# Cosine tiles without table switches, longer runs in the stores, and attention scores packed into the two halves of TensorE's array

## The chip, the cores and the metric

One core of a Trainium2 chip runs the whole program. TensorE (PE) multiplies matrices, VectorE (DVE), ScalarE (ACT) and GpSimd (POOL) work on tiles, SyncE (SP) and in places ACT issue the transfers (DMA). The metric is the device time of one execution in microseconds (us). The kernel before takes 2154.93 us, the median of 3 runs (2151.66 to 2157.36).

## The reference, cut to what matters

`x` is 2048 tokens of width 256, `adj` a sparse 2048 x 2048 adjacency. Four layers add to `x`, and the change touches the first and the fourth:

```
Wh = h @ W.T
sim = Wh @ Wh.T / (norms * norms.T + EPS)
alpha = softmax(where(mask, sim, -inf), axis=1)
x = x + alpha @ Wh                                    # first layer, h = layernorm(x)
...
q = concat([q_c, rope(q_r)]); k = concat([k_c, rope(k_r)])      # 8 heads, 64 + 32 wide
attn = softmax(einsum('bhqd,bhkd->bhqk', q, k) * scale, axis=-1)
o = einsum('bhqk,bhkd->bhqd', attn, v)                # fourth layer, then @ w_o + residual, and 16 experts
```

In the fourth layer c_q, c_kv and k_r are narrow projections of the normalised tokens, from which the heads are made; all heads share the 32 rotary rows of k.

## The kernel before

Everything is computed in fp32 by pairs of f16: a number is its high part plus a low part, and a product takes three matmuls (high x high, low x high, high x low; `matmul3`, L326). A tile is 128 keys by 512 queries in one PSUM bank; T = 16 tiles make a group (all keys for 512 queries), G = 4 groups make all queries. Each engine has its own instruction stream, and semaphores order them; nothing is moved by a scheduler, the order is that of the code.

**Cosine** (`cosine_attention`, L494). A loop over the groups, each with 16 tiles. Per tile PE makes `dots` (6 matmuls), ACT makes the reciprocal of the product of norms by exp(-ln(..)) (`logarithms`, `inverse`), DVE multiplies (`similarity`), ACT takes the exponential (`expo`), DVE masks by the adjacency (`mask`), ACT copies to f16 (`high`), DVE subtracts (`low`), and six tiles later PE sums (`weigh`, 12 matmuls). Ln and Exp stand in batches of eight tiles, with a load of ACT's function table at either change. At a group's end DVE divides and adds to x (`add`), and PE's next group of sums waits for all of that.

**Weights** (`split_weights`, L124). Loaded, scaled by the norm's weights on DVE, then split (high by ACT, low by DVE).

**Heads** (`heads_from_latents`, L1598). Projects the latents to queries, keys and values. Heads 0 and 1 go into SBUF (`qk`, `v`), heads 2 to 7 to DRAM (`qk_dram`, `v_dram`), from which the attention loads them. `qk` holds for each head Q_HI, K_HI, Q_LO, K_LO as 96 rows each. The values lie as [token, head, 130], so a head is stored in runs of 260 bytes. SP issues 72 stores.

**Attention** (`attention`, L1760). 8 heads x 4 groups x 16 tiles = 512 tiles. Per tile PE makes three score matmuls of 97 or 96 rows (`scores`; row 97 of Q_HI holds the negated maxima of the queries, that of K_HI ones, so that the maximum is subtracted in the product), one `look_ahead` (a probe of high x high, 24 tiles ahead, in which DVE finds the maxima) and twelve value matmuls of the tile LAG = 5 earlier (`weigh`). ACT takes the exponential twice, in f32 and in f16; the low part is subtracted by POOL, for each third tile by DVE (`by_dve`, L1788). After tile TURN of each group PE transposes the next group's maxima (`turn`), DVE rounds them (`round_row`), and SP moves them into the row of `qk` by a DMA (L1984). Scores and turns share four banks in turn (`place`, `user`). ACT issues three loads for the head after next at tile 8 of a head (`load_head_high`, `load_head_rest`). SP also loads the experts' weights for the last stage, one part after each of the first 12 rows (`load_experts`, L2087).

Of the kernel before, what the change touches and what calls it, by code (L numbers as in the profile page):

```python
# [35 lines left out]
Q_HI, K_HI, Q_LO, K_LO = range(4)  # L36
ATT_SCALE = 1.0 / float(QK) ** 0.5
# [86 lines left out]
def split_weights(nc, prefix, items, together=None):  # L124


    with ExitStack() as ctx:
# [20 lines left out]

        @block.vector
        def _(dve):  # L150
            steps = s_steps = 0
            for i, (src, sc, hi, lo) in enumerate(items):
                dve.wait_ge(loaded[i], 16 if sc is None else 32)
                if sc is not None:
                    if sc.shape[1] == 1:
                        last = dve.tensor_scalar(raw[i][:, :, :], raw[i][:, :, :], scale[i][:, 0:1], None, ALU.mult)
                    else:
                        for k in range(src.shape[1]):
                            last = dve.tensor_scalar(raw[i][:, k, :], raw[i][:, k, :], scale[i][:, k:k + 1], None, ALU.mult)
                    last.then_inc(scaled, 1)  # L160
                else:
                    dve.engine_nop().then_inc(scaled, 1)
# [43 lines left out]
def normalize_and_turn(nc, prefix, ident, src, width, kind, xT_hi, xT_lo, tok=None, tok_hi=None, tok_lo=None, together=None):  # L206
# [4 lines left out]
    with ExitStack() as ctx:  # L211
# [89 lines left out]
        def _(act):  # L301
            if kind:
                act.wait_ge(var_done, 1)
                act.activation(std[:, :], var[:, :], ACT.Sqrt).then_inc(std_done, 1)
# [189 lines left out]
def cosine_attention(nc, x, wh_hi, wh_lo, whT_hi, whT_lo, norm_row, norm_col, adjT, h_slots):  # L494


    NB, LAG, RB, BATCH = 8, 6, 4, T // 2
    with ExitStack() as ctx:
        s = Scope(nc, ctx, "cos_")
        log_den = s.sb("log_den", [P, T, GN])  # L500
        eps = s.sb("eps", [P, 1])
        rec = [s.sb(f"rec{i}", [P, GN]) for i in range(RB)]
        sim = [s.sb(f"sim{i}", [P, GN]) for i in range(2)]
        ex = [s.sb(f"ex{i}", [P, GN]) for i in range(2)]
        em = [s.sb(f"em{i}", [P, GN]) for i in range(2)]
# [5 lines left out]
        dots = [s.ps(f"dots{i}", [P, GN]) for i in range(4)]  # L511
# [14 lines left out]
        def _(pe):  # L526
            def scores(g, c):
                u = T * g + c
                if past(u, 4):
                    pe.wait_ge(sim_done, u - 3)  # L530
                for k in range(KD):
                    cc, gg = slice(c * P, (c + 1) * P), ds(g * GN, GN)
                    last = matmul3(pe, dots[c % 4][:, :], whT_hi[:, k, cc], whT_lo[:, k, cc],
# [3 lines left out]
            def weigh(g, c):  # L537
                u = T * g + c
                pe.wait_ge(lo_done, u + 1)
                if c == 0 and past(g, 1):  # L540
                    pe.wait_ge(added, TG * g)
                for q in range(TG):
                    qq = slice(q * P, (q + 1) * P)
                    pe.matmul(out[q][:, 0:D + 1], lhsT=e_hi[c % NB][:, qq], rhs=wh_hi[:, c, 0:D + 1], start=c == 0, stop=False)
                    pe.matmul(out[q][:, 0:D], lhsT=e_hi[c % NB][:, qq], rhs=wh_lo[:, c, :], start=False, stop=False)
                    last = pe.matmul(out[q][:, 0:D + 1], lhsT=e_lo[c % NB][:, qq], rhs=wh_hi[:, c, 0:D + 1], start=False, stop=c == T - 1)
                last.then_inc(out_done, 1)

            def group(g, _):
                for c in range(T):  # L550
                    scores(g, c)
                    if c >= LAG:
                        weigh(g, c - LAG)
                    elif past(g, 1):
                        weigh(g - 1, T - LAG + c)

            each(pe, G, 1, group)
            for c in range(T - LAG, T):
                weigh(G - 1, c)

        @block.scalar
        def _(act):
            def logarithms(g, first):


                for c in range(first, first + BATCH):
                    act.activation(log_den[:, c, :], norm_row[:, ds(g * GN, GN)], ACT.Ln, scale=norm_col[:, c:c + 1],
                                   bias=eps[:, :]).then_inc(log_done, 1)

            def inverse(g, c):  # L570
                u = T * g + c
                if past(u, RB):
                    act.wait_ge(sim_done, u - RB + 1)
                act.wait_ge(log_done, u + 1)
                act.activation(rec[c % RB][:, :], log_den[:, c, :], ACT.Exp, scale=-1.0).then_inc(rec_done, 1)

            def expo(g, c):
                u = T * g + c
                act.wait_ge(sim_done, u + 1)
                if past(u, 2):  # L580
                    act.wait_ge(em_done, u - 1)
                act.activation(ex[c % 2][:, :], sim[c % 2][:, :], ACT.Exp).then_inc(ex_done, 1)

            def high(g, c):
                u = T * g + c
                act.wait_ge(em_done, u + 1)
                if past(u, NB):
                    act.wait_ge(out_done, u - NB + 1)
                act.activation(e_hi[c % NB][:, :], em[c % 2][:, :], ACT.Copy).then_inc(hi_done, 1)

            def lagged(g, c, lag, do):

# [1746 lines left out]
```

## Time and profile before

| | us |
|---|---|
| median of 3 runs | 2154.93 |
| profiled execution | 2158.62 |
| its span | 2156.9 |
| PE busy | 1761.1 (82%) |
| DVE busy | 1413.6 (66%) |
| ACT busy | 1225.6 (57%) |
| POOL busy | 516.7 (24%) |
| cosine stage, first score to last sum | 129.36 to 339.8 |
| heads' stores | 1027 to 1107 |
| attention, first score to last value matmul | 1123.8 to 1760.4 |

A share of busy time is a mean over stages that have different limits; each stage is read by itself, by the busy times in its own stretch, by the order and the starts of its instructions, and by what ends the waits there. PE's instructions are pipelined: a matmul's length is not its cost, the distance between two starts is.

### The profile page before, as it was taken

What the parts mean: (1) busy time and instruction counts of PE and PEld (TensorE: products, weight loads), DVE (VectorE), ACT (ScalarE), POOL (GpSimd) and SP (SyncE); (2) the same over time, 40 slices, a digit from 0 to 9 for tenths busy, and PEclk for the clock granted to TensorE, in tenths of its full rate; (3) what the DMA queues carried; (4) which work ended last, traced back from release to release, by engine and by line L of the source; (5) the groups of instructions that cost most, each with busy time, mean ns of one, the idle gap of its engine ahead of it and who ended that gap; (6) DMA issues with size and microseconds to landing.
All of it is one profiled execution on the core that took longest, in us unless ns stands there. A gap on an engine that the chain in (4) does not pass through costs nothing. (4 is left out here: it accounts for less than half of the span.)

```text
span 2156.9 us, 44081 instructions
## 1 busy us (share of the span) xinstructions
PE 1761.1 (82%) x15589; PEld 1119.3 (52%) x15589; DVE 1413.6 (66%) x2766; ACT 1225.6 (57%) x2245; POOL 516.7 (24%) x487
## 2 busy tenths in 40 slices
PE   5478885458888865958649999999999986599997
PEld 4235553247777712824216666666666654355554
DVE  5546557437777697566447777777777744687886
ACT  3388884046556462034318888888888871333332
POOL 0000000410000060002306666666666640000000
PEclk9689996579999996969859999999999986699998
DMA  8030000346665320030960212101101000000001
GB/s 350 5 112 1 0 0 1 108 150 207 215 209 195 117 76 17 1 75 1 197 135 24 62 43 63 41 5 38 41 15 28 2 2 1 0 0 0 0 0 39
DMA packets 104699, 138.98 MB, mean 64 GB/s; under 512 B 34984, under 2 KB 87280, under 8 KB 101104
## 3 DMA queue, kind: packets, MB, share of 16 engines
q1 hardware_dynamic: 99280, 116.09, 17.8%
q10 hardware_dynamic: 2208, 12.63, 2.2%
q0 software_dynamic: 3072, 8.39, 1.2%
q8 instruction: 88, 1.44, 0.3%
q14 instruction: 51, 0.42, 0.1%
HBM read 101.77 MB, written 30.98 MB: 62 GB/s over the span
## 5 line engine op out<-in xcount | busy, mean ns | idle before, releaser
L1929 POOL TENSOR_TENSOR att_p_lo<-att_prob,att_p_hi 128x512 f16<-128x512 f32 x342 | 394.6, 1155 | 292.9 <-ACT att_p_hi L1905 281.7
L1943 DVE TENSOR_REDUCE att_part<-att_probe 128x1 f32<-128x512 f32 x488 | 336.8, 690 | 172.2 <-PE att_probe L1840 172.2
L1904 ACT ACTIVATE att_prob<-att_score 128x512 f32<-128x512 f32 x342 | 204.6, 598 | 64.4 <-PE att_score L1832 26.8
L1859 PE MATMUL att_out<-a1m_v,att_p_hi 128*128 128x65 f16 x2048 | 238.6, 193 | 0.6 <-POOL att_p_lo L1929 0.6
L1861 PE MATMUL att_out<-a1m_v,att_p_lo 128*128 128x65 f16 x2048 | 238.0, 194 | 0.0
L1860 PE MATMUL att_out<-a1m_v,att_p_hi 128*128 128x64 f16 x2048 | 236.6, 191 | 0.0
L1859 PEld LDWEIGHTS att_out<-a1m_v,att_p_hi 128*128 128x128 f16 x2048 | 192.0, 97 | 61.9 <-POOL att_p_lo L1929 0.9
L1860 PEld LDWEIGHTS att_out<-a1m_v,att_p_hi 128*128 128x128 f16 x2048 | 189.9, 97 | 57.1
L1905 ACT ACTIVATE att_p_hi<-att_score 128x512 f16<-128x512 f32 x342 | 203.2, 594 | 0.0
L1830 PE MATMUL att_score<-a1m_qk 97*128 97x512 f16 x512 | 195.3, 381 | 4.4 <-DMA a1m_qk<-att_rows 4.4
L1831 PE MATMUL att_score<-a1m_qk 96*128 96x512 f16 x512 | 194.7, 380 | 0.0
L1832 PE MATMUL att_score<-a1m_qk 96*128 96x512 f16 x512 | 193.6, 378 | 0.0
L1861 PEld LDWEIGHTS att_out<-a1m_v,att_p_lo 128*128 128x128 f16 x2048 | 188.3, 96 | 0.0
L1840 PE MATMUL att_probe<-a1m_qk 96*128 96x512 f16 x488 | 184.7, 379 | 0.0
L1060 ACT ACTIVATE e_act<-e_up,e_b 128x256 f32<-128x256 f32 x184 | 75.3, 493 | 119.0 <-PE e_up L330 119.0
L1972 DVE TENSOR_TENSOR att_p_lo<-att_score,att_p_hi 128x512 f16<-128x512 f32 x170 | 115.8, 681 | 17.3 <-ACT att_score L1899 17.3
L2187 ACT ACTIVATE e_hid_hi<-e_mixed 128x512 f16<-128x512 f32 x68 | 42.8, 630 | 135.4 <-DVE e_mixed L2218 135.4
L328 PE MATMUL e_up<-m_hT_hi,m_w_hi 128*128 128x512 f16 x272 | 104.1, 383 | 18.5 <-DVE m_w_lo L2196 18.5
L328 PE MATMUL e_up<-e_hT,e_w_hi 128*128 128x256 f16 x368 | 103.0, 280 | 18.4 <-DVE e_w_lo L1084 18.0
L1898 ACT ACTIVATE att_p_hi<-att_score 128x512 f16<-128x512 f32 x170 | 101.9, 599 | 24.8 <-PE att_score L1832 6.0
L2207 DVE SCALAR_TENSOR_TENSOR l_res<-e_down,m_comb,l_res 128x256 f32<-128x256 f32 x272 | 112.3, 476 | 0.0
L329 PE MATMUL e_up<-m_hT_lo,m_w_hi 128*128 128x512 f16 x272 | 104.1, 383 | 0.0
(460 smaller groups left out, 4563.7 us busy)
## 6 DMA issues: line engine op xcount, KB each, us to landing
e_raw<-in_L_ffn_W SPq DMA_DIRECT2D x46, 1024.0 KB, 5.9
adj_raw<-in_adj SPq DMA_DIRECT2D x16, 1024.0 KB, 6.4
a1m_qk<-qk_dram ACTq DMA_DIRECT2D x12, 768.0 KB, 7.4
qk_dram<-a1h_part SPq DMA_DIRECT2D x24, 256.0 KB, 5.2
h_slots<-cos_zeros SPq DMA_DIRECT2D x23, 256.0 KB, 3.3
e_rows<-h_slots SPq DMA_DIRECT2D x23, 256.0 KB, 5.1
y_slots<-e_y SPq DMA_DIRECT2D x23, 256.0 KB, 2.2
v_dram<-l_raw SPq DMA_DIRECT2D x6, 520.0 KB, 10.4
```

The costliest lines, as they stand in the source:

```text
L328: pe.matmul(out, lhsT=a_hi, rhs=b_hi, start=first, stop=False)
L1830: pe.matmul(bank[:, :], lhsT=keys[0:QK + 1, K_HI, cc], rhs=keys[0:QK + 1, Q_HI, gg], start=True, stop=False)
L1831: pe.matmul(bank[:, :], lhsT=keys[0:QK, K_HI, cc], rhs=keys[0:QK, Q_LO, gg], start=False, stop=False)
L1832: pe.matmul(bank[:, :], lhsT=keys[0:QK, K_LO, cc], rhs=keys[0:QK, Q_HI, gg], start=False, stop=True).then_inc(scored, 1)
L1840: pe.matmul(bank[:, :], lhsT=keys[0:QK, Q_HI, t * P:(t + 1) * P], rhs=keys[0:QK, K_HI, gg], start=True, stop=True).then_inc(probed, 1)
L1859: pe.matmul(sums, lhsT=hi, rhs=v_hi_one, start=c == 0 and q == 0, stop=False, skip_group_check=True)
L1860: pe.matmul(out[b][:, q, 0:UP], lhsT=hi, rhs=v_lo, start=False, stop=False, skip_group_check=True)
L1861: last = pe.matmul(sums, lhsT=lo, rhs=v_hi_one, start=False, stop=c == T - 1, skip_group_check=True)
L1904: act.activation(prob[i % PB][:, :], bank[:, :], ACT.Exp).then_inc(prob_done, 1)
L1905: act.activation(p_hi[b][:, :], bank[:, :], ACT.Exp).then_inc(hi_done, 1)
L1929: pool.tensor_tensor(p_lo[m % NB][:, :], prob[i % PB][:, :], p_hi[m % NB][:, :], ALU.subtract).then_inc(pool_low, 1)
L1943: dve.tensor_reduce(part[r // T % 2][:, r % T // G, r % G:r % G + 1], bank[:, :], AXF, ALU.max).then_inc(reduced, 1)
```

## The change

Cosine: the loop is written out over 64 tiles. ACT loads one table set that holds both Ln and Exp; `sim` and its exponential are made in place in the PSUM bank of `dots`; the copy to f16 and the subtraction go to POOL; `add` does its four parts one after another and PE waits for each by itself. `split_weights`: the scaling goes from DVE to POOL. At nine places ACT's table is loaded ahead of the block's first wait. Heads: the values lie as [head, token, 130]; the rotary rows of the keys are stored first; `qk` of each head is packed into QA, KA, QB, KB of 128 rows, so that a score is QA x KA, QB x KB and an end of 33 rows (32 rotary rows of Q_HI and K_LO, and the row of maxima). Attention: a pair of tiles makes its four matmuls of 128 rows, and then two ends in the two halves of the array (rows 0 to 32 and 64 to 96). The scores have four banks, probes and turns two others; LAG, FIN and TURN grow by one; the row of maxima goes to two places; a head is loaded by 17 DMAs on SP's queue. The core of the diff:

```diff
+        @block.gpsimd
+        def _(pool):
+            for i, (src, sc, hi, lo) in enumerate(items):
+                pool.wait_ge(loaded[i], 16 if sc is None else 32)
+                if sc is None:
+                    pool.engine_nop().then_inc(scaled, 1)
+                    continue
+                if sc.shape[1] == 1:
+                    last = pool.tensor_scalar(raw[i][:, :, :], raw[i][:, :, :], scale[i][:, 0:1], None, ALU.mult)
+                else:
+                    for k in range(src.shape[1]):
+                        last = pool.tensor_scalar(raw[i][:, k, :], raw[i][:, k, :], scale[i][:, k:k + 1], None, ALU.mult)
+                last.then_inc(scaled, 1)
...
-    NB, LAG, RB, BATCH = 8, 6, 4, T // 2
+    NB, LAG, DB, RB, EB, AHEAD = 8, 6, 4, 4, 4, 2
+    TILES = G * T
...
+                    if c == 0 and g:
+                        pe.wait_ge(added, TG * (g - 1) + q + 1)
...
+                act.activation(dots[u % DB][:, :], dots[u % DB][:, :], ACT.Exp).then_inc(ex_done, 1)
+
+            act.preload_act_table_set("natural_log_exp_and_others")
             act.wait_ge(eps_set, 1)
-            logarithms(0, 0)
-            each(act, G, 1, group)
-            for c in range(T - 2, T):
-                expo(G - 1, c)
-                high(G - 1, c - 1)
-            high(G - 1, T - 1)
+            for u in range(AHEAD):
+                logarithm(u)
+                inverse(u)
+            for u in range(TILES):
+                if u + AHEAD < TILES:
+                    logarithm(u + AHEAD)
+                expo(u)
+                if u + AHEAD < TILES:
+                    inverse(u + AHEAD)
...
+        @block.gpsimd
+        def _(pool):
+            for u in range(TILES):
+                pool.wait_ge(em_done, u + 1)
+                if u >= NB:
+                    pool.wait_ge(out_done, u - NB + 1)
+                pool.tensor_copy(e_hi[u % NB][:, :], em[u % EB][:, :]).then_inc(hi_done, 1)
+                pool.wait_ge(hi_done, u + 1)
+                pool.tensor_tensor(e_lo[u % NB][:, :], em[u % EB][:, :], e_hi[u % NB][:, :], ALU.subtract).then_inc(lo_done, 1)
...
+                dve.tensor_tensor(dots[u % DB][:, :], dots[u % DB][:, :], rec[u % RB][:, :], ALU.mult).then_inc(sim_done, 1)
...
+            for h in range(HEADS):
+                for n, part in ((K_HI, krT[0]), (K_LO, krT[1])):
+                    store_rotary(h, n, part[0:ROPE, :], kr_stored)
...
+                sp.dma_start(v[i][:, :, :] if i < 2 else v_dram[i], V[:, i, :, :]).then_inc(v_stored, 16)
...
+def packed(h, n, lo, hi):
+
+    flat, rope = {Q_HI: ((0, 64, QA, 0), (0, 64, QB, 64)), Q_LO: ((0, 32, QA, 96), (32, 64, QB, 0)),
+                  K_HI: ((0, 64, KA, 0), (0, 32, KA, 96), (32, 64, KB, 0)), K_LO: ((0, 64, KB, 64),)}, {
+                  Q_HI: ((64, 96, QA, 64),), Q_LO: ((64, 96, QB, 32),), K_HI: ((64, 96, KA, 64), (64, 96, KB, 32)), K_LO: ()}
+    return [(b, at, a, z) for a, z, b, at in flat[n] + rope[n] if lo <= a and z <= hi]
+
+
+def load_ends(eng, h, ends, qk_dram, loaded):
+    for b, n in ((0, Q_HI), (1, K_LO)):
+        for at in (0, 64):
+            eng.dma_start(ends[b][at:at + ROPE, :], qk_dram[h, UP:QK, n, :]).then_inc(loaded, 16)
+
+
+def load_head(eng, h, qk, v, qk_dram, v_dram, loaded):
+    for n in (Q_HI, K_HI, Q_LO, K_LO):
+        for b, at, a, z in packed(h, n, 0, QK):
+            eng.dma_start(qk[at:at + z - a, b, :], qk_dram[h, a:z, n, :]).then_inc(loaded, 16)
     eng.dma_start(v[:, :, :], v_dram[h]).then_inc(loaded, 16)
 
 
+HEAD_LOADS = 13
...
+    NB, PB, SB, LAG, FIN, LEAD, TURN = 8, 4, 4, 6, 8, 24, 11
...
+            def wait_for_score(m):
+                if m < SB:
+                    pe.wait_ge(reduced, LEAD - SB + m + 1)
+                elif by_dve(m - SB):
+                    pe.wait_ge(dve_low, dve_lows(m - SB))
                 else:
-                    pe.wait_ge(hi_done, i + 1)
+                    pe.wait_ge(hi_done, m - SB + 1)
...
-                wait_for_bank(place(m))
-                bank, keys = score[place(m) % SB], qk[h % 2]
-                cc, gg = slice(c * P, (c + 1) * P), slice(g * GN, (g + 1) * GN)
-                pe.matmul(bank[:, :], lhsT=keys[0:QK + 1, K_HI, cc], rhs=keys[0:QK + 1, Q_HI, gg], start=True, stop=False)
-                pe.matmul(bank[:, :], lhsT=keys[0:QK, K_HI, cc], rhs=keys[0:QK, Q_LO, gg], start=False, stop=False)
-                pe.matmul(bank[:, :], lhsT=keys[0:QK, K_LO, cc], rhs=keys[0:QK, Q_HI, gg], start=False,
-                          stop=True).then_inc(scored, 1)
+                    pe.wait_ge(moved, 32 * (m // T + 1))
+                gg, keys = slice(g * GN, (g + 1) * GN), qk[h % 2]
+                for i in range(2):
+                    wait_for_score(m + i)
+                    bank, cc = score[(m + i) % SB], slice((c + i) * P, (c + i + 1) * P)
+                    pe.matmul(bank[:, :], lhsT=keys[:, KA, cc], rhs=keys[:, QA, gg], start=True, stop=False)
+                    pe.matmul(bank[:, :], lhsT=keys[:, KB, cc], rhs=keys[:, QB, gg], start=False, stop=False)
+                for i in range(2):
+                    bank, cc, at = score[(m + i) % SB], slice((c + i) * P, (c + i + 1) * P), slice(64 * i, 64 * i + ROPE + 1)
+                    pe.matmul(bank[:, :], lhsT=ends[h % 2][1][at, cc], rhs=ends[h % 2][0][at, gg], start=False,
+                              stop=True).then_inc(scored, 1)
...
+            for m in range(0, TILES, 2):
                 scores(m)
-                if m + LEAD < TILES:
-                    if m >= 2:
-                        pe.wait_ge(reduced, m + LEAD - 1)
-                    look_ahead(m + LEAD, probe[m % 2])
-                if m % T == TURN and m // T + 1 < GROUPS:
-                    wait_for_bank(place(m) + 1)
-                    turn(m // T + 1, score[(place(m) + 1) % SB][0:TG, 0:P])
-                if m >= LAG:
-                    weigh(m - LAG)
+                for i in (m, m + 1):
+                    if i + LEAD < TILES:
+                        wait_for_bank(place(i))
+                        look_ahead(i + LEAD, probe[place(i) % 2])
+                    if i % T == TURN and i // T + 1 < GROUPS:
+                        wait_for_bank(place(i) + 1)
+                        turn(i // T + 1, probe[(place(i) + 1) % 2][0:TG, 0:P])
+                    if i >= LAG:
+                        weigh(i - LAG)
...
-                if m % HEAD == FIN + 1 and 1 <= h < HEADS - 1:
-                    act.wait_ge(weighed, HEAD * h)
-                    load_head_high(act, h + 1, qk[(h + 1) % 2], qk_dram, high_in[(h + 1) % 2])
-                    load_head_rest(act, h + 1, qk[(h + 1) % 2], v[(h + 1) % 2], qk_dram, v_dram, rest_in[(h + 1) % 2])
...
+                for at in (ROPE, 64 + ROPE):
+                    sp.dma_start(ends[b][0][at:at + 1, n % G * GN:(n % G + 1) * GN].rearrange("o (t j) -> o t j", j=P),
+                                 rows[:, :]).then_inc(moved, 16)
+                if n % G == 0 and 1 <= h < HEADS - 1:
+                    sp.wait_ge(weighed, HEAD * h)
+                    load_head(sp, h + 1, qk[1 - b], v[1 - b], qk_dram, v_dram, head_in[1 - b])
+                    load_ends(sp, h + 1, ends[1 - b], qk_dram, ends_in[1 - b])
...
-    V = raw[:, 0:T * HEADS * (2 * UP + 2)].rearrange("p (t h d) -> p t h d", t=T, h=HEADS)
+    V = raw[:, 0:T * HEADS * (2 * UP + 2)].rearrange("p (h t d) -> p h t d", t=T, h=HEADS)
```

The kernel's rows on PE in the attention, one tile before (three score matmuls, the probe, and the first of the four groups of three value matmuls; a name behind "waits" is the semaphore that the instruction waits for):

```order
L1830 MATMUL att_score<-a1m_qk 128x512 [waits att_hi]
L1831 MATMUL att_score<-a1m_qk 128x512
L1832 MATMUL att_score<-a1m_qk 128x512
L1840 MATMUL att_probe<-a1m_qk 128x512 [waits att_reduced]
L1859 MATMUL att_out<-a1m_v,att_p_hi 128x65 [waits att_dve_low]
L1860 MATMUL att_out<-a1m_v,att_p_hi 128x64
L1861 MATMUL att_out<-a1m_v,att_p_lo 128x65
```

and now, a pair of tiles:

```order
L1816 MATMUL att_score<-a1m_qk 128x512 [waits att_dve_low]
L1817 MATMUL att_score<-a1m_qk 128x512
L1816 MATMUL att_score<-a1m_qk 128x512 [waits att_hi]
L1817 MATMUL att_score<-a1m_qk 128x512
L1820 MATMUL att_score<-att_endsq,att_endsk 128x512 x2
L1828 MATMUL att_probe<-a1m_qk 128x512 [waits att_reduced]
L1847 MATMUL att_out<-a1m_v,att_p_hi 128x65 [waits att_pool_low]
...
L1828 MATMUL att_probe<-a1m_qk 128x512 [waits att_reduced]
L1847 MATMUL att_out<-a1m_v,att_p_hi 128x65 [waits att_dve_low]
```

The four long score matmuls of two tiles stand together, the two ends (L1820) behind them, and then twice a probe and the sums of one earlier tile; six score matmuls are six still, two of them in halves of the array. The waits for the banks stand in front of each tile's first one.

On SP, the rows of maxima (att_rows) of groups 4 and 5 before, where the head loads stand on ACT instead:

```order
L2098 DMA l_raw<-in_L_ffn_sh_wg 128x128
L1984 DMA a1m_qk<-att_rows 1x4x128 [waits att_rounded]
L2100 DMA l_raw<-in_L_ffn_r_wu 128x16x128
L1984 DMA a1m_qk<-att_rows 1x4x128 [waits att_rounded]
L2098 DMA l_raw<-in_L_ffn_sh_wu 128x128
```

and now:

```order
L1977 DMA att_endsq<-att_rows 1x4x128 [waits att_rounded]
L1977 DMA att_endsq<-att_rows 1x4x128
L1735 DMA a1m_qk<-qk_dram 64x2048 [waits att_weighed]
...
L1735 DMA a1m_qk<-qk_dram 32x2048 x7
L1735 DMA a1m_qk<-qk_dram 64x2048
L1736 DMA a1m_v<-v_dram 128x2080
L1729 DMA att_endsq<-qk_dram 32x2048 x2
L1729 DMA att_endsk<-qk_dram 32x2048 x2
L2097 DMA l_raw<-in_L_ffn_r_wu 128x16x128
L1977 DMA att_endsq<-att_rows 1x4x128 [waits att_rounded]
```

Between the row of a head's first group and that of its second, 17 loads of the next head now stand on the same queue, behind a wait for the head before.

On ACT in the cosine stage, the work of one tile before (between batches of Ln):

```order
L575 ACTIVATE cos_rec<-cos_log_den 128x512 [waits cos_log,cos_sim]
L582 ACTIVATE cos_ex<-cos_sim 128x512 [waits cos_em,cos_sim]
L589 ACTIVATE cos_e_hi<-cos_em 128x512 [waits cos_out,cos_em]
...
L567 ACTIVATE cos_log_den<-g_norm_row,cos_eps,g_norm_col 128x512 x8
L575 ACT_TABLE_LOAD [waits cos_log]
```

and now, from the stage's first instruction on:

```order
L577 ACT_TABLE_LOAD
L564 ACTIVATE cos_log_den<-g_norm_row,cos_eps,g_norm_col 128x512 [waits cos_eps]
L571 ACTIVATE cos_rec<-cos_log_den 128x512 [waits cos_log]
...
L564 ACTIVATE cos_log_den<-g_norm_row,cos_eps,g_norm_col 128x512 [waits cos_rec]
L575 ACTIVATE cos_dots<-cos_dots 128x512 [waits cos_sim]
L571 ACTIVATE cos_rec<-cos_log_den 128x512 [waits cos_log]
```

The copy to f16 is gone from ACT (it stands on POOL with the subtraction), and each tile's Ln stands by itself, with one table load for the stage.

## Rows read from the trace of the kernel before

**Rows 1.** The page: the span, and the GB/s moved in 40 slices.

```profile
span 2156.9 us, 44081 instructions
...
GB/s 350 5 112 1 0 0 1 108 150 207 215 209 195 117 76 17 1 75 1 197 135 24 62 43 63 41 5 38 41 15 28 2 2 1 0 0 0 0 0 39
```

**Rows 2.** Windows: us, then busy PE, PEld, DVE, ACT, POOL, clock, DMA share, GB/s.

```profile
150.00:200.00 50.00, 44.04 (x288) 28.91 (x288) 35.47 (x60) 49.50 (x81) 0.00 (x0) 0.94 0.00 1
951.00:955.10 4.10, 0.00 (x0) 0.00 (x0) 3.91 (x18) 3.54 (x10) 0.00 (x0) 0.50 0.00 0
1027.00:1102.00 75.00, 33.22 (x121) 12.15 (x119) 26.38 (x43) 19.56 (x36) 17.92 (x16) 0.72 1.08 218
1150.00:1200.00 50.00, 50.00 (x649) 30.51 (x646) 36.15 (x63) 44.30 (x85) 32.42 (x30) 1.00 0.08 24
1215.00:1224.00 9.00, 8.28 (x111) 5.09 (x109) 6.64 (x12) 7.65 (x15) 6.38 (x7) 1.00 0.95 243
```

**Rows 3.** Waits of the cosine stage: us in total, times, longest.

```profile
PE cos_out L544 <- DVE x L648: 23.7, 3, 8.7
```

**Rows 4.** Timeline of PE in the cosine stage: start us, length us, instruction.

```profile
129.36 0.38 PE L328 MATMUL cos_dots<-g_whT_hi 128*128 128x512 f16 x1 [2.97 <-PEq L406]
...
162.01 0.38 PE L328 MATMUL cos_dots<-g_whT_hi 128*128 128x512 f16 x1
...
164.62 0.38 PE L328 MATMUL cos_dots<-g_whT_hi 128*128 128x512 f16 x1
...
339.52 0.27 PE L546 MATMUL cos_out<-g_wh_hi,cos_e_lo 128*128 128x257 f16 x1
```

**Rows 5.** DMA view of the stretch 1008 to 1110, heads' stores.

```profile
DMA packets 20613, 16.90 MB, mean 166 GB/s; under 512 B 17536, under 2 KB 17536, under 8 KB 20608
```

**Rows 6.** Waits of 900 to 1130: us in total, times, longest.

```profile
ACT a1h_part L1700 <- DMA qk_dram<-a1h_part: 26.6, 3, 10.6
```

**Rows 7.** Timeline of PE in the attention: start us, length us, instruction.

```profile
1262.48 0.38 PE L1830 MATMUL att_score<-a1m_qk 97*128 97x512 f16 x1
...
1263.13 0.38 PE L1840 MATMUL att_probe<-a1m_qk 96*128 96x512 f16 x1
1263.34 0.19 PE L1859 MATMUL att_out<-a1m_v,att_p_hi 128*128 128x65 f16 x1
...
1263.71 0.38 PE L1830 MATMUL att_score<-a1m_qk 97*128 97x512 f16 x1
```

**Rows 8.** Groups by line, cosine stage: busy us, mean ns | idle before.

```profile
L628 DVE TENSOR_TENSOR cos_sim<-cos_dots,cos_rec 128x512 f32<-128x512 f32 x64 | 43.7, 685 | 29.8 <-issue 19.0 <-ACT cos_rec L575 10.7
...
L575 ACT ACTIVATE cos_rec<-cos_log_den 128x512 f32<-128x512 f32 x64 | 39.3, 617 | 0.1
...
L567 ACT ACTIVATE cos_log_den<-g_norm_row,cos_eps,g_norm_col 128x512 f32 x48 | 34.5, 800 | 0.1
```

**Rows 9.** Groups by line, attention.

```profile
L1929 POOL TENSOR_TENSOR att_p_lo<-att_prob,att_p_hi 128x512 f16<-128x512 f32 x340 | 392.3, 1155 | 220.8 <-ACT att_p_hi L1905 209.7
```

**Rows 10.** Timeline of SP's queue in the attention.

```profile
1217.58 0.59 SPq L1984 DMA_DIRECT2D a1m_qk<-att_rows  x1
```

**Rows 11.** Timeline of PE in the latents, where tile shapes change.

```profile
986.29 0.38 PE L330 MATMUL lat_key<-a1e_xT_hi,a1e_W_lo 128*32 128x512 f16 x1
986.60 0.83 PE L1457 MATMUL lat_total<-ones,lat_sq 128*128 128x1 f32 x6
...
992.58 0.38 PE L330 MATMUL lat_prod<-a1e_xT_hi,a1e_W_lo 128*128 128x512 f16 x1
992.89 0.39 PE L328 MATMUL lat_key<-a1e_xT_hi,a1e_W_hi 128*32 128x512 f16 x1
```

**Rows 12.** Timeline of DVE in the attention.

```profile
1263.54 0.69 DVE L1943 TENSOR_REDUCE att_part<-att_probe 128x1 f32<-128x512 f32 x1 [0.54 <-PE att_probe L1840]
1264.15 0.68 DVE L1972 TENSOR_TENSOR att_p_lo<-att_score,att_p_hi 128x512 f16<-128x512 f32 x1
```

**Rows 13.** Waits of the attention, 1131 to 1760.

```profile
PE att_score L1830 <- DMA a1m_qk<-att_rows: 3.1, 6, 0.8
```

More of the change, by code:

```diff
@@ L36 @@
 Q_HI, K_HI, Q_LO, K_LO = range(4)
+QA, KA, QB, KB = range(4)
 ATT_SCALE = 1.0 / float(QK) ** 0.5
@@ L547, in weigh @@
+                    pe.matmul(out[q][:, 0:D], lhsT=e_hi[u % NB][:, qq], rhs=wh_lo[:, c, :], start=False, stop=False)
+                    last = pe.matmul(out[q][:, 0:D + 1], lhsT=e_lo[u % NB][:, qq], rhs=wh_hi[:, c, 0:D + 1], start=False, stop=c == T - 1)
                 last.then_inc(out_done, 1)
[L549 to L555, printed above, removed]
@@ L557, in _ @@
-            each(pe, G, 1, group)
-            for c in range(T - LAG, T):
-                weigh(G - 1, c)
+            for u in range(TILES):
+                scores(u)
+                if u >= LAG:
+                    weigh(u - LAG)
+            for u in range(TILES - LAG, TILES):
+                weigh(u)
         @block.scalar
         def _(act):
[L563 to L568, printed above, removed]
@@ L584, in high @@
[L584 to L591, printed above, removed]
-                if c >= lag:
-                    do(g, c - lag)
-                elif past(g, 1):
-                    do(g - 1, c - lag + T)
-            def group(g, _):
-                for c in range(T):
-                    turn = c == 2 or c == BATCH + 2
-                    if turn and past(T * g + c, BATCH):
-                        act.wait_ge(rec_done, T * g + c - 2)
-                    inverse(g, c)
-                    lagged(g, c, 2, expo)
-                    lagged(g, c, 3, high)
-                    if turn:
-                        logarithms(g + c // BATCH, BATCH + 2 - c)
@@ L1775, in attention @@
         part = [s.sb(f"part{i}", [P, TG, G]) for i in range(2)]
+        ends = [[s.sb(f"ends{n}{i}", [P, N], F16) for n in "qk"] for i in range(2)]
         negated, rows = s.sb("negated", [P, TG]), s.sb("rows", [TG, P], F16)
@@ L1953, in round_row @@
                 if n:
-                    dve.wait_ge(moved, 16 * n)
+                    dve.wait_ge(moved, 32 * n)
                 dve.tensor_copy(rows[:, :], bank).then_inc(rounded, 1)
+            for b in range(2):
+                for at in (ROPE, 64 + ROPE):
+                    dve.memset(ends[b][1][at:at + 1, :], 1.0).then_inc(ones_set, 1)
             for r in range(LEAD):
@@ L1967, in _ @@
                 if m + LEAD < TILES:
-                    reduce(m + LEAD, probe[m % 2])
+                    reduce(m + LEAD, probe[place(m) % 2])
                 if m >= 1 and by_dve(m - 1):
```

229 lines of the change are left out of this document (97 added, 132 removed).

## The prediction

> **What bounds the kernel now.** I read the page first, then the busy time of each engine by stretch, then the order of single instructions on TensorE (PE), then the waits and the DMA view. The page gives the span, 2156.9 us, and how fast the DMA engines can go at all: 350 GB/s in the first of 40 slices [rows 1]. The windows show three stages that the change touches, each with another limit.
>
> In the cosine stage ScalarE (ACT) is busy 49.50 of 50 us while PE is busy 44.04 and POOL not at all [rows 2]; at each of the three joints between groups PE also waits for the addition into x, 23.7 us together [rows 3]. The stage runs from the first score matmul at 129.36 to the last weighted sum at 339.52 + 0.27, so 210.4 us, and one tile of PE's work, undisturbed, is 164.62 - 162.01 = 2.61 us [rows 4]. Sixty-four of them are 167.0 us: 43 us lie between what PE needs and what the stage takes.
>
> In the stage that makes the heads, PE is busy 33.22 of 75 us, ACT 19.56, DVE 26.38, and the DMA engines are full (share 1.08) at only 218 GB/s, below the 243 GB/s of the stretch in which a head is loaded later [rows 2]. 17,536 of 20,613 packets there are under 512 B [rows 5]; these are the V stores, 260 B a run. ACT waits 26.6 us for stores to leave its buffers [rows 6].
>
> In the attention PE is the limit: 50.00 of 50 us, clock 1.00, ACT 44.30, DVE 36.15, POOL 32.42 [rows 2]. One tile is 1263.71 - 1262.48 = 1.23 us: three score matmuls and a probe, 0.2165 each (1263.34 - 1262.48 over four), then 12 value matmuls in 0.37 [rows 7].
>
> **The change part by part.**
>
> *Cosine.* Taken away from ACT: the table switches and the copy to f16. What is left per tile is one Ln (34.5/48 = 0.72) and two Exp (0.61 each): 1.95 us. DVE keeps two products of 0.68: 1.37. POOL gets two operations: the subtraction, 1.155 by the same shape in the attention, and a cast. The trace shows no such cast on POOL; it has one operand instead of two, so I put it between 0.2 and 1.155 and take 1.0. POOL then needs 2.2 us a tile, at most 2.3, under PE's 2.61 [rows 4, 8, 9]. So PE becomes the limit: 167.0 us, plus 5 that I allow for the start, for three joints where the addition now overlaps the first weighted sums, and for the tail. 210.4 - 172 = **-38** (-25 if POOL's instructions cost 0.2 more each than the rows, -42 if nothing but PE is seen). What hides POOL's 2.2 us is the six tiles between a score and its use; without that cover every tile would wait.
>
> *Weight splitting.* The scaling of the weight matrices leaves DVE, which is busy 3.91 of 4.1 us in that stretch while PE stands still [rows 2]. On POOL it runs as the weights land, beside DVE's normalisation. **-3** (0 if POOL finishes late, -3.5).
>
> *Table loads* set early at nine places: each of them stood at the head of a block whose first instruction waits for another engine anyway. **0** (-3 to 0).
>
> *Stores of heads.* A V store becomes 128 runs of 4160 B. In 75 us 75 x 218 = 16.35 MB moved. The 16 K-rope stores of 128 KB (2.1 MB) now go out before that stretch, and the packed heads 0 and 1 add about 0.3 MB to it, so 14.5 MB are left. At 243 GB/s that is 60 us, at 350 GB/s 41 us: -15 to -34. Against it: ACT's 16 waits for a part buffer remain, and SP has 84 issues instead of 72, 66 of them in the stretch: at the 0.59 of a small one [rows 10] 39 us. I take **-20** (-8 to -30).
>
> *Scores.* A pair of tiles had 6 x 0.2165 = 1.299 us of score matmuls. Now it has four full ones (0.866) and two ends that stand in the two halves of the array. If they cost one matmul together, 0.2165 is saved per pair, less some 0.03 for the second one's issue: 0.187. But the array changes its shape to do so and changes back for the probe. What that costs is bounded by two places of the trace where the shape changes (128x128 to 128x32 columns, and back): 0.31 us from one start to the next instead of 0.2165, twice, so 0.095 each [rows 11]. Two changes per pair are 0.19 us. So by the row the pair goes from 2.466 to 2.469: **0**. The row is of a column tiling and the change's is of rows; the bounds are no cost, 256 x -0.187 = -48, and 0.19 without any overlap, 256 x 0.19 = +48. I take the row's own 0.095.
>
> The Trainium skill says, in TensorEngine Tiling (Array Packing), section Tiling Modes, that changing the tiling mode drains TensorE, not changing just the tile; the rows of 0.31 agree with it, and by it the pair gains nothing, while if it held for columns alone the sum would be 48 us lower. The skill's TensorE: Matmul & The Clock Gate, Part 3, gives about 4 ns between starts of matmuls in different row groups, which no run here shows; by that figure in place of my 0.03 the estimate falls by 0.026 x 256 = 7 us.
>
> *A new wait for the score bank.* Four banks now hold two pairs. For one tile in three DVE makes the low part, and its bank is free only after that. DVE does it behind the reduction of the next probe: the probe starts 1263.13, the reduction 1263.54, the subtraction 1264.15, and lasts 0.68 [rows 7, 12]: 1.70 after the probe's start. If the tile is the second of a pair, that probe stands behind the next pair's scores, 2.47 + 1.30 us after its own pair's start, so the bank comes free at 5.47; the second KA matmul two pairs on is due at 2 x 2.47 + 0.43 = 5.37. Late by 0.1 plus a semaphore: 0.1 to 0.2 us for 85 of 256 pairs. **+12** (0 to +17). PE has the value matmuls of earlier tiles queued behind it, so the wait is not covered.
>
> *Head loads on SP's queue.* They were on ACT's; they delay the row of maxima already: 3.1 us in six groups, 0.8 longest [rows 13]; the issue of a row is 0.59 us [rows 10]. Now 17 DMAs (13 + 4 ends, 3.1 MB instead of 2.06) stand on SP ahead of the two row DMAs of group 4h+1, from the time the head before is weighed. With S the head's start: first issue S + 6 tiles = S+7.4, 17 x 0.59 = 10 us of issues, S+17.4; data at 243 GB/s 12.8 us, S+21.5; then the row, S+22.5. Its user is tile 16, S+19.7: 3 us late, six heads, 18, and two of the six carry a 1 MB expert load ahead as well; the 3.1 go away. At 350 GB/s it is in time (-3); with the expert loads in full, +30. Behind the waiting row nothing else stands on SP that is due, but PE's whole chain waits. I take **+12**.
>
> Sum against the profiled execution (2156.9 + 1.7 around it = 2158.6, 3.7 above the median of runs, 2154.93): -38 - 3 - 20 + 0 + 12 + 12 = -37, so 2121.6; less 3.7, about **2118 us**.
>
> **The rivals.**
> 1. *The switch is free or nearly so, and the ends overlap.* For it: the rows of a switch are of columns, and halves of the array by rows are nowhere in this trace. Against: the rows of 0.31 [rows 11]. Attention -48 + 24: 2158.6 - 85 - 3.7 = 2070; with half the price 2094.
> 2. *Slower: the ends do not overlap and the switch is paid.* Place: between the two end matmuls of each pair. Price: 0.19 us x 256 = +48, with the two new waits +72, against -61 of the other stages: +11, 2166. It decides from the point where the pair takes over 2.466 + 61/256 = 2.70 us, waits included. For it: the matmuls of 512 columns in the rows follow each other at 0.21 at the least [rows 7], none at 0.03. Against: the halves share neither rows of the array nor a PSUM bank.
> 3. *The ends run in turn, without a switch's price.* The pair is six passes as before: 0, the same time as the forecast. The change would then not do what it says.
> 4. *The loads and the banks cost nothing*, the switch is paid: 2118 - 24 = 2094.
>
> **How the numbers follow.** The forecast with the third rival 0.46, the first and the fourth together 0.41, the second 0.13. The unknown costs of the other stages (cosine 17 wide, stores 22 wide) spread each by some 12. The range reaches down to the first rival, 2066, and up to most of the second, 2164; the forecast's own is 2100 to 2138. A measurement of this kernel can tell some 0.3% (6.5 us) from no change: below 2148.5 lie the forecast, the first and the fourth, and a little of the second, 0.85; within, 0.06; above 2161.4 the rest of the second, 0.09.
>
> **What would show it.** Cosine: ACT busy under 40 of 50, PE over 48, the stage 172 us long; POOL busy near 42 of 50. Stores: no packets of 260 B, ACT's wait for the stores below 10 us. Scores: the start of the first end behind the last KB (0.31 or 0.22), of the second end behind the first (0.03 or 0.22), of the probe behind the second end; a pair of 2.47, 2.28 or 2.66 us. Banks: PE waiting for DVE's subtraction before the second KA, about 85 times. Loads: PE's wait for att_rows in six groups, 3 us each. The forecast is wrong if POOL's cast is dearer than its subtraction, or if the pair is far from 2.47.

## The result and the profile after

The changed kernel takes 2142.92 us (median of 13 runs, 2139.2 to 2150.2) against 2154.93 (13 runs of before): a ratio of 0.9947, interval 0.9936 to 0.9957. It is 12 us faster where 37 were forecast. Its profiled execution has a span of 2139.3 us, 17.6 under that of before. Where the 17.6 come from, each stretch from the start of the first PE instruction named to the start of the second:

| stretch | before | after | difference | forecast |
|---|---|---|---|---|
| cosine (first score to last sum) | 210.2 | 170.2 | -40.0 | -38 |
| weights (first turned tile to first latent) | 24.5 | 22.2 | -2.4 | -3 |
| heads (first product to first probe) | 100.3 | 77.8 | -22.6 | -20 |
| attention (first probe to last value matmul) | 651.2 | 702.1 | +50.9 | +24 |
| everything else | | | -3.5 | 0 |

Three of the four came as worked out; the attention lost twice what it was to lose. The windows of the changed kernel (us, then busy PE, PEld, DVE, ACT, POOL, granted clock, DMA share, GB/s), to be read beside [rows 2]:

```profile
150.00:200.00 50.00, 49.89 (x343) 33.16 (x342) 26.60 (x47) 34.42 (x57) 33.57 (x38) 1.00 0.00 1
980.00:1032.00 52.00, 31.29 (x121) 11.45 (x118) 26.40 (x43) 19.47 (x36) 17.82 (x16) 0.82 0.91 268
1150.00:1200.00 50.00, 45.16 (x544) 23.12 (x545) 29.03 (x51) 34.98 (x69) 26.59 (x25) 0.93 0.38 108
```

In the cosine stage PE is now the limit (49.89 of 50) and ACT is down from 49.50 to 34.42; POOL is at 33.57. The heads' stores move 268 GB/s instead of 218. In the attention PE is no longer full: 45.16 of 50, at a granted clock of 0.93, with POOL, DVE and ACT all less busy than before. None of them took its place; PE waits.

The cosine stage on PE's timeline (start, length), the first score and the last sum, which answer to the outer ones of [rows 4], and the two operations on POOL by line (busy us, mean ns):

```profile
127.65 0.38 PE L332 MATMUL cos_dots<-g_whT_hi 128*128 128x512 f16 x1 [2.98 <-PEq L410]
...
297.84 0.27 PE L548 MATMUL cos_out<-g_wh_hi,cos_e_lo 128*128 128x257 f16 x1
```

```profile
L597 POOL TENSOR_TENSOR cos_e_lo<-cos_em,cos_e_hi 128x512 f16<-128x512 f32 x64 | 74.1, 1158 | 5.1
...
L595 POOL CAST cos_e_hi<-cos_em 128x512 f16<-128x512 f32 x64 | 39.0, 609 | 174.8 <-DVE cos_em L614 174.8
```

The DMA view of the heads' stage (962 to 1042) and ACT's wait for the stores, beside [rows 5] and [rows 6]:

```profile
DMA packets 5870, 18.59 MB, mean 232 GB/s; under 512 B 1353, under 2 KB 1353, under 8 KB 5867
```

```profile
ACT a1h_part L1671 <- DMA qk_dram<-a1h_part: 16.0, 3, 6.8
```

The 260-byte runs are gone (1,353 small packets instead of 17,536), and ACT's wait fell from 26.6 to 16.0 us.

Now the attention, PE's timeline over two pairs; the value matmuls between are left out, `x2` are the two ends:

```profile
1411.41 0.38 PE L1816 MATMUL att_score<-a1m_qk 128*128 128x512 f16 x1
...
1412.06 0.38 PE L1817 MATMUL att_score<-a1m_qk 128*128 128x512 f16 x1
1412.37 0.39 PE L1820 MATMUL att_score<-att_endsq,att_endsk 33*128 33x512 f16 x2
1412.69 0.39 PE L1828 MATMUL att_probe<-a1m_qk 96*128 96x512 f16 x1
...
1413.87 0.38 PE L1816 MATMUL att_score<-a1m_qk 128*128 128x512 f16 x1
1414.09 0.38 PE L1817 MATMUL att_score<-a1m_qk 128*128 128x512 f16 x1
1414.47 0.39 PE L1816 MATMUL att_score<-a1m_qk 128*128 128x512 f16 x1
...
1416.51 0.38 PE L1816 MATMUL att_score<-a1m_qk 128*128 128x512 f16 x1
```

The first pair goes from 1411.41 to 1413.87, 2.46 us, what it took before [rows 7]. The ends start together (the second 0.002 to 0.005 behind the first, in all 256 pairs), 0.31 behind the last long matmul, and the probe follows 0.32 behind them: both changes of shape at the price of [rows 11]. In the second pair the second tile's first matmul comes 0.38 behind the one before, not 0.22 (1414.09 to 1414.47): the wait for the bank that DVE still reads, 0.17 us; that pair takes 2.64. At the full clock 67 pairs have this wait, not the 85 in which DVE makes the low part: behind a turn or a stall, which hold PE up, and at the stage's end, where no probes are left, the wait is missing.

The start of the attention on DVE's timeline:

```profile
1041.00 1.76 DVE L1945 MEMSET att_endsk<- 1x2048 f16 x1 [9.64 <-PEq L1569]
...
1047.74 1.76 DVE L1945 MEMSET att_endsk<- 1x2048 f16 x1 [0.48 <-issue]
1049.54 9.66 DVE L1929 TENSOR_REDUCE att_part<-att_score 128x1 f32<-128x512 f32 x16
```

Four memsets of a single row, 1.76 us each with 0.48 between, stand ahead of the first reduction. In the kernel before, the ones were written in the stage of the heads, beside other work. From the first probe to the first turn it is now 19.1 us, before 10.7.

The head loads on SP's queue, PE over the wait, the window behind it, and the waits of the attention in sum (beside [rows 10], [rows 13]):

```profile
1141.76 1.21 SPq L1977 DMA_DIRECT2D att_endsq<-att_rows  x2
1154.25 6.18 SPq L1735 DMA_DIRECT2D a1m_qk<-qk_dram  x12
...
1163.13 0.77 SPq L2097 DMA_DIRECT2D l_raw<-in_L_ffn_r_wu  x1
1163.95 4.84 SPq L1977 DMA_DIRECT2D att_endsq<-att_rows  x2
...
1341.32 1.29 SPq L1977 DMA_DIRECT2D att_endsq<-att_rows  x2
```

```profile
1166.40 0.38 PE L1828 MATMUL att_probe<-a1m_qk 96*128 96x512 f16 x1
...
1171.56 0.61 PE L1816 MATMUL att_score<-a1m_qk 128*128 128x512 f16 x1 [4.41 <-DMA att_endsq<-att_rows]
...
1347.33 0.39 PE L1816 MATMUL att_score<-a1m_qk 128*128 128x512 f16 x1 [1.65 <-DMA att_endsq<-att_rows]
```

```profile
1172.00:1180.00 8.00, 8.00 (x68) 3.72 (x66) 3.27 (x5) 3.87 (x8) 1.72 (x2) 0.65 0.00 0
```

```profile
PE att_score L1816 <- DMA att_endsq<-att_rows: 17.9, 7, 4.5
```

Here the row of maxima is issued behind 17 loads and an expert's, and the issue of its two DMAs takes 4.84 us, where it takes 1.21 with nothing ahead of it (1141.76; that of the one DMA of before took 0.59). This and the next head (5.47) are the only two with an expert's load; in the four later ones the issue takes about 1.3 (1341.32) and PE waits 1.6 to 1.8. In the head shown PE stands still for 4.41 us, and the first matmul behind the stall takes 0.61 instead of 0.38: the granted clock from 1172 to 1180 is 0.65, so for 70% of that stretch it was at the lower level (1.2 GHz, 0.50). PE had been at 2.4 GHz until it stood still. In all the attention has four such stretches, 20.5 us together, where before had none once it was running: behind both long waits (4.41 and 4.48) and behind two of the four short ones (1.71 and 1.59, but not 1.65 and 1.84). The pairs of tiles that run in them take 2.9 to 4.5 us instead of 2.46, 8.4 too much in sum.

The turn of the maxima:

```profile
1423.46 0.38 PE L1828 MATMUL att_probe<-a1m_qk 96*128 96x512 f16 x1
1424.05 0.27 PE L1833 MATMUL att_probe<-ident,att_negated 128*4 128x128 f32 x1 [0.20 <-DVE att_part L1929]
...
1424.52 0.38 PE L1816 MATMUL att_score<-a1m_qk 128*128 128x512 f16 x1
```

From the probe to the next score 1.06 us; a tile without a turn takes 0.59 there (in all_four below, 1404.89 to 1405.48 is that step). The turn takes the bank of the last but one probe, whose reduction isn't done.

So the attention's +50.9 come apart: memsets +8.4; waits for rows 17.9 - 4.4 = +13.5 (4.4 is the 3.1 of [rows 13] and 1.3 for the stage's first row); half clock behind the stalls +8.4; banks 67 x 0.165 = +11; turns 31 x 0.37 = +11.5; the pairs themselves 256 x -0.007 = -2 (2.459 in the median of all_four below, 2.466 before). Sum +51.

### The profile page after: what moved, and what is told of

Same layout as the page of the kernel before. It is cut to its first block and busy times, and to the rows that moved or that the text cites. A ratio compares the mean times of both kernels' runs of the same rounds, so it can differ in the third digit from the quotient of the medians.

```text
span 2139.3 us, 43884 instructions
## 1 busy us (share of the span) xinstructions
PE 1767.8 (83%) x15589; PEld 1060.4 (50%) x15589; DVE 1368.8 (64%) x2688; ACT 1141.9 (53%) x2157; POOL 637.9 (30%) x631
## 3 DMA queue, kind: packets, MB, share of 16 engines
q1 hardware_dynamic: 91376, 137.68, 20.5%
## 5 line engine op out<-in xcount | busy, mean ns | idle before, releaser
L1929 DVE TENSOR_REDUCE att_part<-att_probe 128x1 f32<-128x512 f32 x488 | 322.5, 685 | 227.8 <-PE att_probe L1828 227.8
L1816 PE MATMUL att_score<-a1m_qk 128*128 128x512 f16 x512 | 197.3, 385 | 18.2 <-DMA att_endsq<-att_rows 17.9
L1817 PE MATMUL att_score<-a1m_qk 128*128 128x512 f16 x512 | 196.9, 385 | 0.0
L1828 PE MATMUL att_probe<-a1m_qk 96*128 96x512 f16 x488 | 189.7, 390 | 0.0
L334 PE MATMUL e_up<-m_hT_hi,m_w_lo 128*128 128x512 f16 x272 | 103.7, 381 | 0.0
```

Of the source, the lines that this page charges most:

```text
L1816: pe.matmul(bank[:, :], lhsT=keys[:, KA, cc], rhs=keys[:, QA, gg], start=True, stop=False)
L1817: pe.matmul(bank[:, :], lhsT=keys[:, KB, cc], rhs=keys[:, QB, gg], start=False, stop=False)
L1828: pe.matmul(bank[:, :], lhsT=keys[0:QK, QA, t * P:(t + 1) * P], rhs=keys[0:QK, KA, gg], start=True, stop=True).then_inc(probed, 1)
L1929: dve.tensor_reduce(part[r // T % 2][:, r % T // G, r % G:r % G + 1], bank[:, :], AXF, ALU.max).then_inc(reduced, 1)
```

## The experiments

The theory: the packed scores came out even, and the loss lies in four things around them (memsets, loads ahead of a row with the half clock behind, bank waits, turns). The rival: the packing itself costs, and what looks like separate waits is one loss that moves when a wait is taken away. Times are medians; before took 2155.5, 2157.2 and 2157.2 beside the three sets.

**ones_on_pool.** The loop stands in POOL's block, ahead of its tiles, no more in DVE's.

```diff
             for b in range(2):
                 for at in (ROPE, 64 + ROPE):
-                    dve.memset(ends[b][1][at:at + 1, :], 1.0).then_inc(ones_set, 1)
+                    pool.memset(ends[b][1][at:at + 1, :], 1.0).then_inc(ones_set, 1)
```

> Changed kernel, but the four memsets that write the rows of ones at the start of the attention stand on POOL instead of at the head of DVE's stream. Theory (the attention lost its time outside the scores): DVE's first reduction of a look-ahead starts about 8.4 us earlier, 2143 becomes 2135. Rival (the start waits for the first row of maxima and the loads of the ends anyway): the wait is only renamed, 2143 within 3.

2136.9 us (0.9915, 0.989 to 0.994). The attention is 693.8 us, 8.3 shorter; the waits for rows grew by 2.0, to 19.9, and DVE's first reduction now waits for the first probe, not for memsets:

```profile
1040.47 9.66 DVE L1932 TENSOR_REDUCE att_part<-att_score 128x1 f32<-128x512 f32 x16 [10.01 <-PE att_score L1828]
```

**loads_later.**

```diff
-                if n % G == 0 and 1 <= h < HEADS - 1:
+                if n % G == 1 and 1 <= h < HEADS - 1:
```

> Changed kernel, but the 17 loads of the next head stand on SP behind the row of maxima of a head's second group, not ahead of it. Theory: PE's six waits for the rows (15.7 us) go, and with them the four stretches of half clock behind them (20.5 us at half clock, some 8 us): 2143 becomes 2119. Rival 1 (the stall is only put off, to the next row or to the next head's first probe): 2140. Rival 2 (the low clock has nothing to do with the stalls): 2127, and low stretches remain inside the attention.

2118.1 us (0.9826, 0.980 to 0.985); the attention 678.1, 24.0 shorter. The six waits are gone (only that of the stage's first row is left), and so is the low clock:

```profile
PE att_score L1816 <- DMA att_endsq<-att_rows: 2.2, 1, 2.2
```

```profile
1150.00:1200.00 50.00, 49.57 (x623) 25.47 (x622) 33.97 (x60) 41.11 (x82) 30.96 (x29) 1.00 0.33 87
```

15.7 of the 24.0 are the waits; the other 8.3 answer to the 8.4 of the half clock, which no longer occurs between the stage's start and its end. The stall wasn't put off, so the first rival falls, and the second with it.

**dve_first.**

```diff
-        by_dve = lambda m: m % 3 == 2
-        dve_lows = lambda m: (m + 1) // 3
-        pool_lows = lambda m: m + 1 - (m + 1) // 3
+        by_dve = lambda m: m % 6 in (2, 4)
+        dve_lows = lambda m: 2 * (m // 6) + (m % 6 >= 2) + (m % 6 >= 4)
+        pool_lows = lambda m: m + 1 - dve_lows(m)
```

> Changed kernel, but DVE makes the low parts of tiles 2 and 4 of each six (both the first of a pair) instead of each third tile. Theory: the wait of 0.17 us for the bank of a second tile, 85 times, goes: 2143 becomes 2129. Rival (POOL now has tiles 5, 0 and 1 of neighbouring pairs in a row and comes late): 2143 or over, with PE waiting for POOL's low parts.

2131.2 us (0.9881, 0.986 to 0.991); the attention 693.0, 9.1 shorter where 14 were expected. No pair at the full clock has the bank wait any more, so its 11 us are gone, and POOL doesn't come late. But the waits for rows grew:

```profile
PE att_score L1816 <- DMA att_endsq<-att_rows: 21.2, 7, 4.7
```

They were 17.9. A faster PE comes to the same late row sooner and gives 3.3 us back.

**turn_later.**

```diff
+                    if i >= LAG:
+                        weigh(i - LAG)
                     if i % T == TURN and i // T + 1 < GROUPS:
                         wait_for_bank(place(i) + 1)
                         turn(i // T + 1, probe[(place(i) + 1) % 2][0:TG, 0:P])
-                    if i >= LAG:
-                        weigh(i - LAG)
```

> Changed kernel, but the turn of the next group's maxima stands behind the value matmuls of its tile instead of ahead of them. Theory: the turn waits 0.36 us for the reduction of the probe that had the bank; behind 0.37 us of value matmuls it waits for nothing, 31 times: 2143 becomes 2132. Rival (the turn costs what it costs, or the next probe waits for the rounding in its place): 2143 within 3.

2136.6 us (0.9903, 0.988 to 0.993): 6 us instead of 11, the attention 697.0. The turn's wait is gone, and the waits for rows again grew, to 21.3. That is halfway between the two expectations. Most of the missing half lies in those waits, 3.4 us more, and in a fifth stretch at the lower clock, 23.9 us of it in place of 20.5.

**all_four** has the four edits together.

> Changed kernel with all four edits (ones on POOL, loads behind the second row, low parts of DVE on first tiles, turn behind the values). Theory (four separate losses beside the scores): the gains add up, 6 + 25 + 12 + 6 = 49: 2143 becomes 2094, a group of 16 tiles takes 19.7 us. Rival (they hide one another): 2105 or over.

2085.2 us (0.9671, 0.965 to 0.969): 58 us under the changed kernel, 9 more than the four by themselves. In the three runs that keep the late rows the waits for them grew by 2.0, 3.3 and 3.4; without late rows nothing is given back. PE's timeline and window:

```profile
1401.15 0.38 PE L1816 MATMUL att_score<-a1m_qk 128*128 128x512 f16 x1
...
1403.61 0.38 PE L1816 MATMUL att_score<-a1m_qk 128*128 128x512 f16 x1
...
1404.57 0.39 PE L1820 MATMUL att_score<-att_endsq,att_endsk 33*128 33x512 f16 x2
1404.89 0.39 PE L1828 MATMUL att_probe<-a1m_qk 96*128 96x512 f16 x1
...
1405.48 0.38 PE L1828 MATMUL att_probe<-a1m_qk 96*128 96x512 f16 x1
...
1406.07 0.27 PE L1833 MATMUL att_probe<-ident,att_negated 128*4 128x128 f32 x1
1406.17 0.38 PE L1816 MATMUL att_score<-a1m_qk 128*128 128x512 f16 x1
```

```profile
1150.00:1200.00 50.00, 50.00 (x647) 26.96 (x646) 34.84 (x61) 42.25 (x83) 32.72 (x31) 1.00 0.33 89
```

A pair without a turn is 2.46 throughout, the turn's tile costs 0.69 from probe to score (1405.48 to 1406.17), and PE is full at full clock. This is faster than both kernels; the two runs within 5 us of it, whole_array and three_passes below, differ from it by 0.2% and less, which is no more than executions of one kernel differ.

**whole_array** takes the halves away: the ends get 97 rows, with zeros in those that held nothing. One load of an end's keys falls away, and SP waits for POOL's memsets of zeros and ones before its first row (neither is shown).

```diff
-                    bank, cc, at = score[(m + i) % SB], slice((c + i) * P, (c + i + 1) * P), slice(64 * i, 64 * i + ROPE + 1)
+                    bank, cc, at = score[(m + i) % SB], slice((c + i) * P, (c + i + 1) * P), slice(0, 64 + ROPE + 1)
...
+                pool.memset(ends[b][1][2 * ROPE:P, :], 0.0).then_inc(zeros_set, 1)
```

> As all_four, but the ends have 97 rows (zeros between and behind the 33), so that each runs in the whole array, one after the other, without a change of shape; one load of an end's keys is left out. Theory (a change of shape costs 0.095 us, twice a pair, and the overlap of the ends saves 0.2165): 2.455 us a pair becomes 2.466, the same time within 3 us. Rival 1 (the change of shape is nearly free in the kernel and only the overlap counts): 40 us slower. Rival 2 (the halves do not overlap): 48 us faster.

2089.6 us (0.9692, 0.967 to 0.971), 4 over all_four. Two whole matmuls without a change of shape:

```profile
1401.57 0.38 PE L1815 MATMUL att_score<-a1m_qk 128*128 128x512 f16 x1
...
1402.43 0.60 PE L1819 MATMUL att_score<-att_endsq,att_endsk 97*128 97x512 f16 x2
1402.87 0.38 PE L1827 MATMUL att_probe<-a1m_qk 96*128 96x512 f16 x1
...
1404.03 0.38 PE L1815 MATMUL att_score<-a1m_qk 128*128 128x512 f16 x1
```

The ends start 0.22 behind the last score and the probe 0.44 behind the first of them; the pair is again 2.46 (2.466 in the median, 2.459 in all_four). What the halves save, the two changes take.

**same_half** and **ends_apart** take that sum apart. The first is one line; the second drops the second loop over the pair's tiles, so that each end stands in the first loop behind its tile's two long matmuls.

```diff
-                    bank, cc, at = score[(m + i) % SB], slice((c + i) * P, (c + i + 1) * P), slice(64 * i, 64 * i + ROPE + 1)
+                    bank, cc, at = score[(m + i) % SB], slice((c + i) * P, (c + i + 1) * P), slice(0, ROPE + 1)
...
                     pe.matmul(bank[:, :], lhsT=keys[:, KB, cc], rhs=keys[:, QB, gg], start=False, stop=False)
-                for i in range(2):
                     bank, cc, at = score[(m + i) % SB], slice((c + i) * P, (c + i + 1) * P), slice(64 * i, 64 * i + ROPE + 1)
```

> As all_four, but both ends of a pair use the rows 0 to 32, the same half of the array, so that they can't stand in it at once. Theory (the two halves do run at once, and the change of shape is paid once for both): the pair grows from 2.455 by some 0.21 us, 256 times: 2085 becomes 2139. Rival (the halves run in turn in any case, and it is the change of shape that is cheaper than 0.095): 2085 within 4.

> As all_four, but each end stands directly behind its own tile's second score matmul, so that the array changes its shape four times a pair and the ends never meet. Theory (0.095 us a change, 0.2165 an end that is alone): 0.19 + 0.21 more a pair, 2085 becomes 2188. Rival (a change costs little, the end what it costs): 2139.

same_half 2147.2 us (0.9956, 0.994 to 0.997), ends_apart 2200.9 (1.0209, 1.019 to 1.023), 62 and 116 over all_four. Their pairs, same_half first:

```profile
1402.51 0.38 PE L1816 MATMUL att_score<-a1m_qk 128*128 128x512 f16 x1
...
1403.46 0.60 PE L1820 MATMUL att_score<-att_endsq,att_endsk 33*128 33x512 f16 x2
1404.00 0.39 PE L1828 MATMUL att_probe<-a1m_qk 96*128 96x512 f16 x1
...
1405.17 0.38 PE L1816 MATMUL att_score<-a1m_qk 128*128 128x512 f16 x1
```

```profile
1402.86 0.38 PE L1816 MATMUL att_score<-a1m_qk 128*128 128x512 f16 x1
...
1403.38 0.39 PE L1819 MATMUL att_score<-att_endsq,att_endsk 33*128 33x512 f16 x1
1403.70 0.39 PE L1816 MATMUL att_score<-a1m_qk 128*128 128x512 f16 x1
...
1405.74 0.38 PE L1816 MATMUL att_score<-a1m_qk 128*128 128x512 f16 x1
```

2.66 and 2.88 us here, 2.67 and 2.88 in the median. Two ends that can't stand in the array at once cost 0.21 more, so the halves do run together; two more changes cost another 0.21, 0.1 each. Of the 62, 54 are 256 x 0.21; in both runs the lower clock at the stage's start also lasts longer, 47.8 us against 30.7 in the trace's clock record, and why it does stays open.

**three_passes** is the kernel before with the new cosine stage, weight splitting, table loads, layout of the values and early rotary rows; two pieces of its edit against the kernel before:

```diff
-    V = raw[:, 0:T * HEADS * (2 * UP + 2)].rearrange("p (t h d) -> p t h d", t=T, h=HEADS)
+    V = raw[:, 0:T * HEADS * (2 * UP + 2)].rearrange("p (h t d) -> p h t d", t=T, h=HEADS)
...
+            store_keys_rope(range(HEADS))
             sp.wait_ge(v_ones, 1)
```

> The kernel before with the new cosine stage, weight splitting, table loads, layout of the values and the rotary rows of the keys stored first; heads and attention as before (three score matmuls a tile, head loads on ACT's queue). Theory (the stages outside the attention give some 66 us, and the packed attention gives none of it itself): 2155 - 40 - 3 - 20 = 2092, as fast as all_four. Rival (part of the 22 us of the stores comes from the packed layout): 2100 or over.

2088.1 us (0.9682, 0.966 to 0.970). Its heads' stage is 75.9 us without any packing, its attention 652.4. So the parts of the change outside the attention are worth 69 us on their own, and the packed attention as it was written took 55 of them back.

**short_runs** is the changed kernel with the old layout of the values (the first diff line above, the other way round).

> Changed kernel, but the values lie as [token, head, 130] again, so that a head is stored in 2048 runs of 260 bytes. Theory (the short runs fill the DMA engines): the stage of the heads is some 16 us longer, 2143 becomes 2159. Rival (the rotary rows stored ahead made the gain): 2143 within 4.

2163.5 us (1.0031, 1.002 to 1.004), 20.5 over the changed kernel. The heads' stage is 98.0 us, and the small packets are back:

```profile
DMA packets 21253, 18.66 MB, mean 187 GB/s; under 512 B 17744, under 2 KB 17744, under 8 KB 21250
```

## Why the prediction was wrong

Right, by its own steps: PE as the cosine stage's limit at 2.61 us a tile (170.2 us against 172); POOL under it, with more room than thought, since the cast takes 0.61 and not the 1.0 that was chosen; the stores, whose gain is that of the long runs (20.5 of 22.6 in short_runs); a pair of scores at no gain, by the very rows of a change of shape, so that the first and the second rival both fell. ACT's wait for the stores was to fall below 10 us and fell to 16.0; the gain came all the same. The weights' stretch is 2.4 us shorter for a forecast of 3; the table loads were put at nothing, and everything else together is 3.5 us shorter. No run takes either of these two by itself.

Two terms came out right in part by luck. The bank waits, +11 for +12, are 67 of 0.17 and not 85 of 0.14. The waits for rows, 15.7 in six groups less the 3.1 of before, +12.6 for +12, were to be 3 us each and are 4.4 twice and 1.6 to 1.8 four times; the 12 was chosen between -3 and +30. In the four PE went on at S+22.4, as forecast (S+22.5), but it had come to the row at S+20.7 and not at S+19.7. The data's end at S+21.5 is also 1.3 more than the step's own terms give, 7.4 + 12.8. And the 0.03 us for the issue of a pair's second end came from no row: the starts lie 0.002 to 0.005 apart, as the smaller of the step's two figures has it, and a pair came out 0.007 cheaper than before and not 0.003 dearer.

A change of shape costs the same between the whole array and its row halves as [rows 11] show for columns: 0.31 and 0.32 from start to start in the attention, and 0.1 for each change added in ends_apart. The Trainium skill's rule that a change of tiling mode drains TensorE (TensorEngine Tiling (Array Packing), Tiling Modes) agrees with that.

Wrong: the sum of the attention, +24 for +51, by terms that weren't in it at all.
- *The memsets.* The step "Head loads on SP's queue" counted what moved to SP, but no step counted what moved to DVE. The ones left the heads' stage, where they stood beside other work, for the head of DVE's stream, where the first reduction waits: 8.4 us.
- *The turn.* The step "A new wait for the score bank" followed the score banks alone. The turn had moved to the probes' two banks as well, and waits for the reduction of the last probe but one: 0.37 each, 11.5 us.
- *The clock.* The step "Head loads" priced the stalls as the time PE stands still. Behind 4.4 us of it PE ran at the lower clock for the next 6; loads_later shows 8.3 us beyond the waits.

Together these are 28 us that the sum put at nothing, against a miss of 27 in the attention. The range held the time, at its slow side, and "faster" was right; the size was off by a factor of three. The third rival fell with same_half. The fourth, the loads and banks at nothing, 2094, was worth more than it was priced at: all_four, which also drops the memsets and the turn's wait, takes 2085.

## What to carry to other kernels

When a bank or a row changes its owner, list everyone who uses the new place (the turn, the ones), not only the instruction that the change is about. A stall of PE costs more than its length when the clock falls behind it: here 15.7 us of waits took another 8. When a late transfer sets the pace, part of what is saved elsewhere goes into the wait for it (3.3 of 11 us in dve_first), so take the late transfer away first and judge the rest afterwards.

## What the runs showed of the hardware

A memset of one row of 2048 f16 takes DVE 1.76 us, about as long as two and a half reductions of 128 x 512 (0.69). Two matmuls of 33 rows and 512 columns in two halves of the array take the time of one (0.39 from first start to last end, against 0.60 in one half), but a change between whole and half array costs 0.1 us each way (0.31 from start to start in place of 0.2165), so that one such pair between two changes gains nothing. Of six stalls of PE in one attention, two of 4.4 us and two of the four of 1.6 to 1.8 us were followed by the lower clock.
